# Expert stage of a vision tower: matmul operands filled up to 128 rows, and one expert's rounded copies moved to another engine

## The edit

`choose`, `w3T`, `b3`, `b3_hi` and `bias3` get 128 rows in place of 24. The added rows are zero: `choose` and `b3` are filled up in DRAM, and VectorE zeroes both `w3T` tiles once, ahead of the loop; after that 24 rows of them are written for each chunk as before. The matmuls with `choose` and `bias3` then go over 128 rows. Apart from this, the two `g_hi` copies of the second expert (expert 1) leave ScalarE's list, where they stood behind the table loads, and stand in VectorE's, behind expert 1.

```diff
-        choose = sb("choose", ROWS, E * P, dt=F32R)
+        choose = sb("choose", P, E * P, dt=F32R)
...
-        w3, bias3 = sb("w3", P, NT * ROWS, dt=F32R), sb("bias3", ROWS, D, dt=F32R)
-        w3T = [sb(f"w3T{i}", ROWS, CHUNK, dt=F32R) for i in range(2)]
-        b3, b3_hi = sb("b3", ROWS, D), sb("b3_hi", ROWS, D, dt=F32R)
+        w3, bias3 = sb("w3", P, NT * ROWS, dt=F32R), sb("bias3", P, D, dt=F32R)
+        w3T = [sb(f"w3T{i}", P, CHUNK, dt=F32R) for i in range(2)]
+        b3, b3_hi = sb("b3", P, D), sb("b3_hi", P, D, dt=F32R)
...
-                    rows = ROWS if kind == "choose" else P
-                    sp.dma_start(stage[p % 4][0:rows, :], dram["moe_" + kind][:, k * PIECE:(k + 1) * PIECE]
+                    sp.dma_start(stage[p % 4][:, :], dram["moe_" + kind][:, k * PIECE:(k + 1) * PIECE]
...
                     if b:
                         gelu(i, 2, 0)
-                        high(i, 1, 0)
                         gelu(i, 2, 1)
-                        high(i, 1, 1)
                         gelu(i, 3, 0)
...
+                for i in range(2):
+                    v.tensor_scalar(heads(w3T[i][:, :], NT), over(core.ident, NT), 0.0, None, ALU.mult).then_inc(s["empty"], 1)
+                dve.wait_ge(s["empty"], 2)
...
                         expert(i, 0)
                         expert(i, 1)
+                        for half_ in range(2):
+                            n = 16 * i + 2 + half_
+                            dve.wait_ge(s["weighted"], n + 1)
+                            dve.wait_ge(s["g_hi"], n)
+                            at_least(dve, s["down"], 8 * i - 2)
+                            rows = slice(half_ * CHUNK, (half_ + 1) * CHUNK)
+                            v.tensor_copy(g_hi[1][:, rows], hid[1][:, rows]).then_inc(s["g_hi"], 1)
...
-                                    v.tensor_copy(choose[:, piece], src[0:ROWS, :]).then_inc(s["choose"], 1)
+                                    v.tensor_copy(choose[:, piece], src[:, :]).then_inc(s["choose"], 1)
...
-                        v.tensor_copy(w3T[par][:, :], bank[7][0:ROWS, P:P + CHUNK]).then_inc(s["w3T"], 1)
+                        v.tensor_copy(w3T[par][0:ROWS, :], bank[7][0:ROWS, P:P + CHUNK]).then_inc(s["w3T"], 1)
...
-    r["moe_down_b3"] = np.concatenate([b, b, b])
+    r["moe_down_b3"] = np.concatenate([b, b, b, np.zeros((P - 3 * EXPERTS, D), np.float32)])
...
-    r["moe_choose"] = np.concatenate([chosen, chosen, 0 * chosen]).astype(np.float32)
+    r["moe_choose"] = np.concatenate([chosen, chosen, np.zeros((P - 2 * EXPERTS, EXPERTS * P))]).astype(np.float32)
```

More of the change, by code:

```diff
@@ L929, in experts @@
         names = ("w_hi w_lo x_hi x_lo h_hi h_lo sq_hi sq_lo const_r b_hi b3 lnv b1 ch sq ssq rstd xn router gap half tokw w3_hi w3 w3T_ps w3T "
-                 "d_hi d_lo choose up gelu hid by_w weighted g_hi g_lo down out chain_a chain_b")
+                 "d_hi d_lo choose empty up gelu hid by_w weighted g_hi g_lo down out chain_a chain_b")
         s = {n: core.sem("moe_" + n) for n in names.split()}
@@ L1241, in step @@
                             dve.wait_ge(s["b_hi"], 1)
-                            v.scalar_tensor_tensor(out=bias3[:, :], in0=b3_hi[:, :].bitcast(F32), scalar=core.low[0:ROWS, :],
+                            v.scalar_tensor_tensor(out=bias3[:, :], in0=b3_hi[:, :].bitcast(F32), scalar=core.low,
                                                    in1=b3[:, :], op0=ALU.mult, op1=ALU.add).then_inc(s["b3"], 1)
```

## What the kernel has to compute

```python
logits = x @ router_w + router_b
top_w, sel = jax.lax.top_k(logits, 2)
top_w = jax.nn.softmax(top_w, axis=-1)
tok_w = jnp.zeros((T, E)).at[jnp.arange(T)[:, None], sel].add(top_w)
def body(acc, params):                       # once for each of 8 experts
    Wgu, bgu, Wd, bd, w_e = params           # Wgu 128 x 512, Wd 256 x 128
    gate, up = jnp.split(x @ Wgu + bgu, 2, axis=-1)
    act = (up + 1.0) * (gate * jax.nn.sigmoid(1.702 * gate))
    return acc + (act @ Wd + bd) * w_e[:, None], None
```

## Baseline

| | |
|---|---|
| median of 3 runs | 3098.57 us |
| profiled execution: own time, span | 3097.1 us, 3095.2 us |
| TensorE matmul busy | 2735.2 us (88%) |
| VectorE busy | 2234.8 us (72%) |
| ScalarE busy | 2053.1 us (66%) |
| GpSimd busy | 1137.1 us (37%) |
| rounded copies `g_hi` on ScalarE, all experts | 384 x 507 ns = 194.2 us, first at 1266.6, last at 2028.1 us |

### Its profile

How to read it: one execution, slowest core, us unless ns; L and a number is a source line. 1 busy time by engine, 2 the same in 40 slices (tenths; PEclk the granted TensorE clock), 3 DMA queues, 4 the chain that set the end, 5 groups by cost and what they waited for, 6 DMA issues and landing times. The chain is left out here.

```text
span 3095.2 us, 53093 instructions
## 1 busy us (share of the span) xinstructions
PE 2735.2 (88%) x14540; PEld 2273.8 (73%) x14540; DVE 2234.8 (72%) x6775; ACT 2053.1 (66%) x4409; POOL 1137.1 (37%) x1368
## 2 busy tenths in 40 slices
PE   8789999999999998799999999988886777676766
PEld 6578888888888887688888888865664556555555
DVE  4366676676676673666766667675568999999997
ACT  1255655655655553667676676676587999898986
POOL 0033443443443443455656655512302232222221
PEclk9899999999999999899999999998997888787878
DMA  8433323323323321100000000000000000000000
GB/s 323 129 71 74 78 63 73 77 63 73 77 63 73 77 64 40 57 1 0 0 0 0 0 0 0 0 0 0 0 0 1 4 9 6 8 6 8 6 9 14
DMA packets 100893, 119.65 MB, mean 39 GB/s; under 512 B 18597, under 2 KB 93629, under 8 KB 100654
## 3 DMA queue, kind: packets, MB, share of 16 engines
q1 hardware_dynamic: 100350, 117.47, 14.4%
q10 hardware_dynamic: 432, 0.99, 0.1%
HBM read 38.18 MB, written 4.72 MB: 14 GB/s over the span
## 5 line engine op out<-in xcount | busy, mean ns | idle before, releaser
L959 POOL TENSOR_TENSOR moe_g_lo<-moe_hid,moe_g_hi 128x384 fp32r<-128x384 f32 x384 | 385.7, 1009 | 312.0 <-ACT moe_g_hi L1115 233.0
L1211 DVE SCALAR_TENSOR_TENSOR moe_hid<-banks,moe_up_b,moe_gel 128x384 f32<-128x384 f32 x384 | 236.3, 615 | 168.3 <-ACT moe_gel L1107 168.0
L1107 ACT ACTIVATE moe_gel<-banks,moe_up_b 128x384 f32<-128x384 f32 x384 | 223.3, 581 | 181.2 <-PE banks L1012 173.7
L569 PE MATMUL banks<-att_u_hi,att_m_lo 128*128 128x288 f32 x1024 | 331.1, 323 | 2.2 <-DVE att_z L836 0.8
L570 PE MATMUL banks<-att_u_hi,att_m_hi 128*128 128x288 f32 x1024 | 302.0, 295 | 0.0
L571 PE MATMUL banks<-att_u_lo,att_m_hi 128*128 128x288 f32 x1024 | 300.9, 294 | 0.0
L518 POOL TENSOR_TENSOR att_zs<-att_z 128x576 f32<-128x576 f32 x128 | 201.4, 1594 | 191.7 <-ACT att_z L734 126.1
L1010 PE MATMUL banks<-moe_x_hi,moe_w_lo 128*128 128x384 f32 x768 | 267.5, 348 | 0.8 <-DVE moe_hid L1211 0.8
L1012 PE MATMUL banks<-moe_x_hi,moe_w_hi 128*128 128x384 f32 x768 | 259.0, 337 | 0.0
L1011 PE MATMUL banks<-moe_x_lo,moe_w_hi 128*128 128x384 f32 x768 | 258.2, 336 | 0.0
L1219 DVE TENSOR_TENSOR moe_hid<-moe_hid,banks 128x384 f32<-128x384 f32 x384 | 213.0, 555 | 54.1 <-PE banks L1020 24.6
(11 more groups left out here) (367 smaller groups left out, 8202.4 us busy)
## 6 DMA issues: line engine op xcount, KB each, us to landing
x<-in_x SPq DMA_DIRECT2D x32, 858.0 KB, 4.6
att_kk<-att_k_hi SPq DMA_DIRECT2D x256, 72.0 KB, 2.1
att_kk<-att_k_lo SPq DMA_DIRECT2D x256, 72.0 KB, 2.1
att_qq<-att_q_hi SPq DMA_DIRECT2D x256, 72.0 KB, 2.1
att_qq<-att_q_lo SPq DMA_DIRECT2D x256, 72.0 KB, 2.1
out_tokens<-pat_final SPq DMA_DIRECT2D x24, 192.0 KB, 2.1
fold_w<-in_att_w SPq DMA_DIRECT2D x1, 2048.0 KB, 17.8
moe_stage<-in_moe_up SPq DMA_DIRECT2D x8, 256.0 KB, 3.3
```

Source lines behind the costliest of these rows:

```text
L569: mm(out, w["m_lo"][:, m], u_hi[:, of_head(h)], start=h == 0, stop=False)
L959: nc.gpsimd.tensor_tensor(g_lo[e % 2][:, half_], hid[e % 2][:, half_], g_hi[e % 4][:, half_].bitcast(F32), ALU.subtract).then_inc(s["g_lo" ...
L1107: f(gel[c][:, :], bank[2 * c][:, 0:CHUNK], ACT.Gelu_apprx_sigmoid, bias=up_b[:, 4 * e + c:4 * e + c + 1]).then_inc(s["gelu"], 1)
L1211: v.scalar_tensor_tensor(out=rows, in0=bank[2 * c + 1][:, 0:CHUNK], scalar=up_b1[:, m:m + 1], in1=gel[c][:, :], op0=ALU.add, op1=ALU.mult) ...
```

## Timing with the edit

Run time went down by 0.73%.

The kernel after takes 3075.75 us, median of four runs (3073.86 to 3077.71), against 3098.53 us of the kernel before on the same chip: 22.8 us less, ratio 0.9927 (95% interval 0.9909 to 0.9944). The profiled execution took 3076.73 us, its span is 3074.9 us.

A forecast was written before the change was run, and what follows sets the result against it. TensorE's own sequence was taken to bound the expert stage's 24 steps: 77 us from removed row switches less 24 us of returning waits gives 53 us gained, so 3045 us, range 3025 to 3066.

The forecast's parts named there:

- the price of switching the row count: Expert stage, around each 24-row matmul: 0.40 us lost going from 128 rows and back; 8 per step, 77 us in all.
- the term for what comes back in waits for VectorE: Expert stage: TensorE, running sooner into VectorE's results, gives back 1.0 us a step, 24 us in all.
- a relief of about 1 us a step: ScalarE's Ln and Exp table loads: moving two copies of 0.507 us each frees about 1 us a step.
- The rival, that the gap belonged to the matmul's semaphores: Around the 24-row matmul: padding leaves the gap, VectorE's extra copies delay up-projection 0.3 us a step; 3106 us, slower 0.03.

## Looking back

### Why the prediction was right about the padding and wrong about what comes back

The forecast was 3045 us, with 3025 to 3066 as the range; 3075.75 us were measured. The direction was right, the time lies outside. A step is the work on one chunk of tokens; there are 24.

- **Main cause: the padding took away nearly what it was expected to take, and more than two thirds of it came back as waits of TensorE.** The forecast read 0.40 us in the starts around each matmul over 24 rows (four intervals in 1.10 us where four of 128 rows take 0.70) as the price of switching the row count, not of that matmul's semaphores, and made 8 x 0.40 = 3.2 us a step of it, 77 us in all. That is borne out: with 128 rows the same four intervals take 0.71 us, with the semaphores unchanged, and the eight places of a step give 3.06 us, 73 us in all. The step fell by 0.93 us only (31.97 to 31.04). With the padding alone, the copies left on ScalarE, the kernel took 3069.69 us; with the moved copies alone 3101.80 against 3099.96 us, ratio 1.0004 (0.9994 to 1.0013). So the gain is the padding's. That a switch costs time agrees with the Trainium skill, page "TensorEngine Tiling (Array Packing)", section "Key Properties", by which changing the tiling mode drains TensorE. It gives no figure; neither a drain as such nor whether 24 rows are another mode is seen in the trace, only the 0.40 us.
- **The step that failed is the term for what comes back in waits for VectorE, put at 1.0 us a step (24 us).** It measured 2.1 us a step (3.06 less 0.93), 51 us. The waits say the same: TensorE's weight loads waited for VectorE for 36.0 us in 400 us in place of 7.1, which is 2.2 us a step more. With the measured terms the forecast's sum is 73 - 51 = 22 us, and 22.8 were measured.
- **Most of what was missed is one small operation behind GpSimd.** The sum of a token's two weights, 24 columns, took 1.03 to 1.04 us in place of 0.18 in 19 of the 24 steps and 0.9 in three more. In the faster order it starts 0.01 to 0.02 us after a GpSimd operation of 1.01 us, where it had started 0.05 us ahead of it, and expert 6's up-projection waits for what VectorE does next. With one operand of the sum in PSUM it takes 0.18 us even behind GpSimd, and the kernel 3058.43 us, 17.3 us less, which lies in the forecast's range. The Trainium skill's page "SBUF — State Buffer", section "SBUF: two separate sides", says that VectorE and GpSimd share a pair of ports as an exclusive lock, that a VectorE operation with two SBUF inputs needs it against a GpSimd operation that reads SBUF, and that the one that comes second is blocked until the first has ended; the trace agrees, 1.04 us beside 1.01 us. The forecast took a round 1.0 us for all waits, looked for most of them around ScalarE's table loads, and had no term for a VectorE operation that GpSimd holds: in the kernel before, the sum had never started behind one.
- **ScalarE's table loads do hold TensorE, as the forecast said, but the moved copies, which it counted as a relief of about 1 us a step there, gave none.** VectorE took 1.57 us for the pair (0.35 and 1.22, the second behind the GpSimd operation that the first had released), and TensorE then waited for the sum behind them, ahead of the bias matmul. With the rounded values made from PSUM instead, that wait went and the same time was lost one expert later: 3072.55 us. What bounds that stretch is 4.35 us on ScalarE from one gelu (the activation of the hidden values) to the next, two table loads of 1.28 us among them. In a kernel with the sum's operand and the rounded values both taken from PSUM, leaving the loads out and putting plain copies in place of Ln and Exp brought the step from 30.34 to 29.42 us, 22 us over the stage. Part of that wait stood there before the change: all waits of TensorE for VectorE were 0.6 us a step then.
- **The rest**, 11.3 us of waits in 400 us (0.8 us a step) with the sum freed and the loads left out, lies ahead of the second halves of experts 5 and 6, where VectorE does the router's small operations between their products. That these operations are the reason is read from the order of the starts; no run took that work away.
- **The rival, that the gap belonged to the matmul's semaphores and the kernel would end at 3106 us, fell**: with the semaphores unchanged and 128 rows the gap is gone.

### What to carry to other kernels

When the engine that sets the pace loses a stop that occurs many times, the other engines' slack in each stretch is what limits the gain: take it stretch by stretch (time between one result and the next that the pace setter asks for), not from busy shares, which were 77% for VectorE and 69% for ScalarE here after the change. A short VectorE operation with two operands in SBUF, close to GpSimd operations of 1 us, can cost 0.2 or 1 us depending on which starts first; where it stands ahead of what TensorE waits for, give it an operand in PSUM. And a matmul over few rows between matmuls over 128 rows can be dearer than the same one filled up with zeros: here by 0.40 us each.

### What was not expected of the hardware

A race of a few hundredths of a microsecond between VectorE and GpSimd decides over 0.86 us, and the order fell the same way in all but two of the 24 steps, so it looks like a fixed cost: 0.18 or 0.19 us for the weights' sum in every step before, a median of 1.03 us after. With the padding alone four steps of the steady stretch escaped and took 30.27 us in place of 31.05. Not every operation is held: one with a single operand in SBUF ran its 0.15 us right behind GpSimd. And 24 rows cost 0.40 us more than 128 rows around one matmul, half of it ahead of the matmul that follows (0.37 us from start to start, in place of 0.17).
